# Merged self-attention and context stage: rope work last in each queue and in halves, queries projected four steps apart

**Trace summary.** One profiled execution on the slowest core, in us unless ns is written; L12 is line 12 of the kernel. 1 busy time (PEld: TensorE's weight loads), 2 busy tenths in 40 slices (PEclk: granted clock), 3 DMA queues, 4 the chain that ended last, 5 costly groups with the idle time before them and its releaser, 6 DMA issues. The chain is left out here.

```text
span 1982.8 us, 36021 instructions
## 1 busy us (share of the span) xinstructions
PE 1796.9 (91%) x12048; PEld 1335.4 (67%) x12048; DVE 1173.6 (59%) x1873; ACT 1117.9 (56%) x2844; POOL 859.7 (43%) x662
## 2 busy tenths in 40 slices
PE   4579889879898689999999999999999969999998
PEld 3367667667676467777777777777777735555555
DVE  6345555564554455545555555555456568877786
ACT  2355656556554255656556655566555456666664
POOL 0225325335234144544445444554435326666664
PEclk9679899899898899999999999999999979999999
DMA  6122212222222210201111111102010021111102
GB/s 239 41 76 91 97 59 88 92 70 77 89 75 95 87 33 22 64 11 48 37 42 42 32 42 42 42 11 63 21 42 23 0 87 42 43 42 42 42 0 86
DMA packets 101543, 113.00 MB, mean 57 GB/s; under 512 B 11969, under 2 KB 69953, under 8 KB 100801
## 3 DMA queue, kind: packets, MB, share of 16 engines
q1 hardware_dynamic: 96448, 110.18, 17.5%
q10 hardware_dynamic: 4992, 1.48, 0.3%
HBM read 87.52 MB, written 24.12 MB: 56 GB/s over the span
## 5 line engine op out<-in xcount | busy, mean ns | idle before, releaser
L1328 ACT ACTIVATE pr_x<-psX,mx_x 128x64 f32<-128x64 f32 x512 | 152.9, 325 | 220.3 <-DVE mx_x L1401 220.3
L1369 POOL TENSOR_TENSOR pr_x<-pr_x,rinv_x 128x512 f32<-128x512 f32 x64 | 66.9, 1046 | 401.7 <-DVE rinv_x L1407 401.7
L114 PE MATMUL psX<-xtx_h,wq_h 128*128 128x512 f32 x512 | 213.9, 418 | 3.9 <-issue 3.9
L1360 POOL TENSOR_TENSOR swx<-swx,sinx 128x512 f32<-128x512 f32 x128 | 173.6, 1357 | 93.7 <-ACT swx L1311 91.8
L114 PE MATMUL psX<-wo_h,ot_h 128*128 128x512 f32 x512 | 206.1, 403 | 0.0
L115 PE MATMUL psX<-xtx_l,wq_h 128*128 128x512 f32 x512 | 201.6, 394 | 0.0
L116 PE MATMUL psX<-xtx_h,wq_l 128*128 128x512 f32 x512 | 201.6, 394 | 0.0
L115 PE MATMUL psX<-wo_l,ot_h 128*128 128x512 f32 x512 | 200.2, 391 | 0.0
L116 PE MATMUL psX<-wo_h,ot_l 128*128 128x512 f32 x512 | 199.5, 390 | 0.0
L1363 POOL TENSOR_TENSOR t1x<-t1x,swx 128x512 f32<-128x512 f32 x128 | 179.8, 1405 | 18.7 <-POOL swx L1360 0.4
L1595 PE MATMUL psF<-xtf_h,wgu 128*128 128x512 f16 x448 | 173.6, 387 | 7.3 <-issue 2.8
(11 more groups left out here) (203 smaller groups left out, 4991.3 us busy)
## 6 DMA issues: line engine op xcount, KB each, us to landing
w_raw<-in_wv SPq DMA_DIRECT2D x32, 256.0 KB, 3.1
w_raw<-in_wk SPq DMA_DIRECT2D x32, 256.0 KB, 2.9
v_scratch<-v_out SPq DMA_DIRECT2D x32, 256.0 KB, 2.9
k_scratch<-k_out SPq DMA_DIRECT2D x32, 256.0 KB, 2.5
stage_x<-in_wq SPq DMA_DIRECT2D x32, 256.0 KB, 2.7
k_x<-k_scratch SPq DMA_DIRECT2D x32, 256.0 KB, 3.5
v_x<-v_scratch SPq DMA_DIRECT2D x32, 256.0 KB, 3.6
stage_x<-in_wo SPq DMA_DIRECT2D x32, 256.0 KB, 2.6
```

The source lines that it names most:

```text
L114: nc.tensor.matmul(out, wh, xh, start=first, stop=False)
L1328: last = nc.scalar.activation(pr[:, o:o + S], psS[n][:, c * S:(c + 1) * S], ACT.Exp, bias=mx[:, n * 8 + c:n * 8 + c + 1], accum_out=sums[: ...
L1360: nc.gpsimd.tensor_tensor(sw[:, o:o + GT], sw[:, o:o + GT], sinx[:, c:c + GT], ALU.mult).then_inc(s_t2.sem, 1)
```

**Starting point.**

- median of 3 runs: 1975.15 us (1974.63 to 1982.47)
- the profiled execution: 1984.56 us, span 1982.8 us
- TensorE matmul busy: 1796.9 us (91% of the span)
- VectorE busy: 1173.6 us (59%)
- ScalarE busy: 1117.9 us (56%)
- GpSimd busy: 859.7 us (43%)

**Task.**

```python
def _L0_attn_ref(hidden_states, w_qkv, b_qkv, w_dense, b_dense):
    qkv = jnp.einsum('bsh,oh->bso', hidden_states, w_qkv) + b_qkv
    qkv = qkv.reshape(B, S, N_KV, Q_PER_KV + 2, HEAD_DIM)
    q = qkv[:, :, :, :Q_PER_KV].reshape(B, S, N_HEADS, HEAD_DIM)
    k = qkv[:, :, :, Q_PER_KV]
    v = qkv[:, :, :, Q_PER_KV + 1]
...
    q = _rope(q, cos, sin)
    k = _rope(k, cos, sin)
...
    scores = jnp.einsum('bqhd,bkhd->bhqk', q, k) * SM_SCALE
    scores = jnp.where(mask[None, None], scores, jnp.finfo(scores.dtype).min)
    probs = jax.nn.softmax(scores, axis=-1)
    ctx = jnp.einsum('bhqk,bkhd->bqhd', probs, v).reshape(B, S, HIDDEN)
    out = jnp.einsum('bsh,oh->bso', ctx, w_dense) + b_dense
...
# cross-attention: its keys and values, from ctx_4096
k = (key @ Wk).reshape(nb, q_len, KVH, D).transpose(0, 2, 1, 3)
v = (value @ Wv).reshape(nb, q_len, KVH, D).transpose(0, 2, 1, 3)
k = k * cos + _rotate_half(k) * sin
...
x = x + _L0_attn_ref(_layernorm(x, axis=-1), ...)
x = x + _L0_xattn_ref(_layernorm(x, axis=-1), ctx_4096, ctx_4096, ...)
x = x + _L0_ffn_ref(_layernorm(x, axis=-1), ...)
```

**Change tried.** The table of places is changed: the key projection and the first query's are both at -6, the other queries' at -2, 2 and 6 (before: -6, -5, -3, 2, 5); v, the context's transposes, keys, values, the weights' splitting and the loads that go with them move by a step here and there. In the order within a step, `rope_hi` and `rope_lo` go from near the front to behind the evictions, `rope_lo` is cut into two halves that stand in steps 3 and 4 after the projection, `y_out` goes ahead of the other late evictions, and `y` follows `dense` directly. The change to `readers` and `last_reads` gives a list of signals in place of one, with the same waits.

```diff
--- before.py
+++ after.py
@@ -415,13 +415,13 @@
         UNITS, FIRST = 16, 6
 
         LN, LN_T = (-10, -10, -9, -8), (-10, -9, -8, -7)
-        PROJ = (-6, -5, -3, 2, 5)
+        PROJ = (-6, -6, -2, 2, 6)
         SPREAD = (-3, -1, 3, 7)
-        V, V_TURN = (-6,), (0,)
-        CT = (0, 1, 3, 5)
-        KEY = (6, 7, 8, 9, 12, 13, 14, 15)
-        VALUE = (5, 6, 7, 8, 11, 12, 14, 15)
-        SPLIT = (1, 2, 3, 4, 5, 6, 7, 8, 9, 9, 10, 10, 11, 12, 13, 14)
+        V, V_TURN = (-5,), (0,)
+        CT = (1, 3, 4, 5)
+        KEY = (7, 8, 9, 10, 12, 13, 14, 15)
+        VALUE = (5, 6, 7, 8, 12, 13, 15, 16)
+        SPLIT = (1, 2, 3, 4, 5, 6, 8, 9, 9, 10, 10, 11, 11, 12, 13, 14)
         CHUNK = [("v", 0, k) for k in range(KT)] + [("k", n) for n in range(4)]
         CHUNK += [("v", 1, k) for k in range(KT)] + [("k", n) for n in range(4, 8)]
         steps = []
@@ -444,8 +444,6 @@
             unit("softmax", 0)
             put("ln", LN)
             put("krope", KEY, 2)
-            put("rope_hi", PROJ, 2)
-            put("rope_lo", PROJ, 3)
             put("w", SPLIT)
             unit("dense_out", 17, 4)
             put("lnT_out", LN_T, 1)
@@ -456,25 +454,28 @@
             unit("score", -1)
             unit("norm", 3, 8, 2)
 
+            unit("y_out", 18, 4)
             put("v_turn_out", V_TURN, 1)
             put("cv_out", VALUE, 1)
             put("ck_out", KEY, 1)
             put("v_out", V, 1)
             put("proj_out", PROJ, 1)
-            unit("y_out", 18, 4)
+            put("rope_hi", PROJ, 2)
+            put("rope_lo", PROJ, 3)
+            put("rope_lo_rest", PROJ, 4)
             put("spread", SPREAD)
             put("cs", (1,))
 
             unit("dense", 16, 4)
+            unit("y", 17, 4)
             put("lnT", LN_T)
             put("ct", CT)
-            put("ct_next", (1, 2, 6, 6))
+            put("ct_next", (2, 4, 6, 6))
             put("v_turn", V_TURN)
             put("cv", VALUE)
             put("ck", KEY)
             put("v", V)
             put("proj", PROJ)
-            unit("y", 17, 4)
 
         USES = ("lnT", "v", "v_turn", "proj", "dense", "y", "ct", "ck", "cv")
         uses = [x for x in steps if x[0] in USES]
@@ -486,9 +487,9 @@
                 return [x for x in steps if x[2] == (1 if i < 0 else 0)]
             return steps
 
-        def readers(kind, n):
-            return {"lnT": (s_xl, n), "v": (s_v32, n), "v_turn": (s_vl, n), "proj": (s_t1, n), "dense": (s_cl, n),
-                    "y": (s_xr, n), "ct": (x_cl, n), "ck": (k_t1, n), "cv": (v_s, n)}[kind]
+        def readers(kind):
+            return {"lnT": [s_xl], "v": [s_v32], "v_turn": [s_vl], "proj": [s_t1], "dense": [s_cl],
+                    "y": [s_xr], "ct": [x_cl], "ck": [k_t1], "cv": [v_s]}[kind]
 
         class Products:
 
@@ -509,8 +510,7 @@
                 if n < 0:
                     n, turn = max(k for k in range(len(uses)) if k % 3 == n % 3), turn - 1
                 kind, event, ahead = uses[n]
-                signal, event = readers(kind, event)
-                return signal.sem, signal.at(turn + ahead, event)
+                return [(signal.sem, signal.at(turn + ahead, event)) for signal in readers(kind)]
 
         def program(eng, step, before_last=lambda: None):
 
@@ -639,7 +639,8 @@
 
             def step(i, kind, n, bank, use):
                 if kind in USES:
-                    pe.wait_ge(*bank.last_reads(use))
+                    for read, value in bank.last_reads(use):
+                        pe.wait_ge(read, value)
                 if kind == "lnT":
                     pe.wait_ge(s_xn.sem, s_xn.at(i, n))
                     for k in range(KT):
@@ -914,14 +915,15 @@
                                                    ALU.add, ALU.mult).then_inc(s_t1.sem, 1)
                     nc.vector.scalar_tensor_tensor(r3(sw[:, o:o + GT]), r3(sw[:, o:o + GT]), bias_s, b3(m["sin_a"]),
                                                    ALU.add, ALU.mult).then_inc(s_t2.sem, 1)
-                if kind == "rope_lo" and n > 0:
+                if kind in ("rope_lo", "rope_lo_rest") and n > 0:
                     o, j = 0, n - 1
                     v.wait_ge(s_rh.sem, s_rh.at(i, n))
-                    for h in range(HPG):
+                    for h in ((0, 1) if kind == "rope_lo" else (2, 3)):
                         last = nc.vector.scalar_tensor_tensor(head(qm_l, j, h), batches(t1[:, o:o + GT]),
                                                               m["hmask"][:, h:h + 1], head(qm_h, j, h),
                                                               ALU.mult, ALU.subtract)
-                    last.then_inc(s_ql.sem, 1)
+                    if kind == "rope_lo_rest":
+                        last.then_inc(s_ql.sem, 1)
                 if kind == "softmax":
                     o = (n % 2) * 512
                     p3 = psS[n % 2][:, :].rearrange("p (c k) -> p c k", k=S)
```

**Effect.** Change in run time: -0.97%.

The changed kernel takes 1957.03 us (median of 4 runs, 1956.01 to 1958.98) against 1974.89 us for the kernel before beside it (4 runs): ratio 0.9903, 95% interval [0.9877, 0.9929]. The forecast was 1957 us.

The account below looks back on a forecast made before the run. TensorE was taken to bound the merged stage, held up by late evictions from VectorE's queue order. 1975.15 less 18 us of waits gave about 1957 us, range 1935 to 1985.

Parts of the forecast that it names:

- ScalarE's order: Merged stage: the same move of rope work behind the evictions in ScalarE's queue, counted as nothing.
- VectorE's whole rope subtraction: Merged stage: holds VectorE for 4.83 us ahead of two evictions TensorE needs; the change moves it behind them.
- one half of the subtraction: VectorE's queue, merged stage: after the cut at most this, about 2.4 us, stands before the next step's evictions.
- three waits of TensorE: 100 to 640 us: cosine product 9.6 + 5.6 us, low half of transposed x 10.8; 18 of 26.0 us go.
- the wait for a projection's own eviction: TensorE, 100 to 640 us: 8.2 us for a projection's rope eviction, which stays in place; nothing counted.
- The larger term: Merged stage: a steadier TensorE may be granted more clock; held by the range, with no us in the sum.
- The rival: Masked queries land at step's end before their scores: 2 us at 16 places, 32 us back, about 1989 us; slower 0.18.

**Why the total was right and the mechanism was not.**

**The main cause.** What makes the change a gain is that ScalarE's rope work no longer stands near the front of each step: the high part of the masked queries, four copies that take about 2.6 us together, now comes behind ScalarE's evictions. With only that part put back ahead of them the changed kernel took 2004.68 us, 1.2% over the kernel before, against 1957.03 us for the whole change, 1.0% under it; from 100 to 640 us TensorE then waits 37.8 us for the evictions of the transposed probabilities, of v and of dense's transposed input, where the whole change has 13.8. With both VectorE's and ScalarE's rope work put back the gain was gone (ratio 1.0009), and with only VectorE's put back it was larger (0.9810). In these four kernels ScalarE's move is worth 2.0 to 2.2% whichever way VectorE's stands. The prediction counted ScalarE's order as nothing. That step failed, and it is the one that carries the result.

The trace of the kernel before had a sign of it. Of the 10.8 us that TensorE waits for the low half of the transposed x, 4.0 stand behind ScalarE's copies, while VectorE itself is idle, as here:

```profile
288.04 2.54 ACT L786 ACTIVATE qm_h<-t1a,small 128x512 f16<-128x512 f32 x4
291.12 0.60 ACT L762 ACTIVATE xta_h<-psA 128x512 fp32r<-128x512 f32 x1
291.75 0.69 DVE L893 TENSOR_TENSOR xta_l<-psA,xta_h 128x512 fp32r<-128x512 f32 x1 [3.83 <-ACT xta_h L762]
292.57 0.65 PE L646 MATMUL psA<-ident,v32a 128*128 128x128 f32 x4 [1.98 <-DVE xta_l L893]
```

**What this does not show.** The queues were taken apart only in the changed kernel, with the new places and the halves. In the kernel before, the four longest waits of the steady turns, 3.19 to 3.33 us each, do stand behind VectorE's whole subtraction of 3.74 to 4.83 us, as the prediction had it; ScalarE's copies for them were done earlier. How much of the gain each queue would bring in the old places, or with the subtraction whole, is open.

**In the changed kernel VectorE's order works the other way.** The prediction had VectorE's whole rope subtraction, 4.83 us ahead of two evictions, as the thing that the change takes away. With only VectorE's halves put back ahead of its evictions, and all else as changed, the kernel took 1942.40 us (ratio 0.981 to before), 15 us less than the change; by the traces all of that is TensorE's idle time in the stage (77.5 us against 93.1). With ScalarE's part first, VectorE's halves last cost about as much (ratio 1.0122 against 1.0009). An eviction on VectorE first waits for the copy of its high part on ScalarE, so work put ahead of it can fill a gap (2.20 us idle in one step of the changed kernel); put last, the half stands ahead of the next step's row maximum, and exponentials, transposes of the probabilities and the context products follow from that maximum. ScalarE's waits for it from 100 to 640 us are 92.9 us in the changed kernel and 67.6 with the halves ahead. The 4.83 us before the two evictions were real; what the prediction missed is that moving the block to the step's end moves the wait to the softmax chain. One part of the cost may be another: put last, the halves run beside more GpSimd work and take 18.2 us a steady turn, where they take 15.4 put first. No run separates the two.

**The cut matters more than was allowed.** The prediction had at most one half of the subtraction, about 2.4 us, stand before the next step's evictions. The halves took 1.40 to 3.38 us. With the cut alone undone the kernel took 1974.78 us (ratio 0.9972), and a whole subtraction of up to 5.19 us then stood ahead of the next maximum. The parts do not add up: the order alone in the old places gave 0.9931, the new places alone 0.9962, the whole 0.9903. In the new places the order brought nothing with the subtraction whole (0.9962 without it, 0.9972 with it) and 1.1% with the halves (1.0009 and 0.9903); the cut in turn paid only with the order.

**The sum.** 18 us were to come out of three waits of TensorE, 26.0 us together, for the product with the cosine and for the transposed x, both of which VectorE evicts. Between the two traces these waits fell by 8.3 us; the wait for a projection's own eviction, counted as nothing, fell by 5.8; and others grew (for a residual's eviction from 5.1 to 11.7 us). Idle time of TensorE in the merged stage fell by 12.2 us in all. Of that 7.9 us lie before the first turn, which the prediction did not look at, and where the new places alone already bring 5.7; 5.2 in the first turn; and only 3.0 in the two steady turns together (the second and third full turns of the loop). The larger term, 15.7 us of shorter busy time for the same matmuls, was named in the prediction and priced at nothing: the granted clock in the steady turns rose from 0.89 and 0.90 to 0.96. The traces differ by 28 us, the medians by 18, since the profiled execution of before was a long one. That the forecast met the median to a tenth of a microsecond is chance.

**The clock.** TensorE is granted one of two levels, 1.2 or 2.4 GHz (0.50 and 1.00 in the rows). In the kernel before, after a wait of 3.19 us, a 512-column matmul was issued every 0.43 us once the first was through:

```profile
499.21 0.76 PE L114 MATMUL psA<-ctx_h,wkx_h 128*128 128x512 f32 x1 [3.19 <-DVE t1k L981]
499.77 0.63 PE L115 MATMUL psA<-ctx_l,wkx_h 128*128 128x512 f32 x1
500.19 0.63 PE L116 MATMUL psA<-ctx_h,wkx_l 128*128 128x512 f32 x1
```

Its granted clock over these 4 us is 0.50:

```profile
499.00:503.00 4.00, 3.79 (x9) 3.05 (x10) 2.57 (x4) 0.65 (x2) 2.52 (x2) 0.50 0.05 20
```

In the changed kernel, after a wait of 2.67 us, one was issued every 0.23 us, again from the second on:

```profile
441.33 0.50 PE L114 MATMUL psA<-xta_h,wv_h 128*128 128x512 f32 x1 [2.67 <-DVE t1k L983]
441.67 0.40 PE L115 MATMUL psA<-xta_l,wv_h 128*128 128x512 f32 x1
441.90 0.39 PE L116 MATMUL psA<-xta_h,wv_l 128*128 128x512 f32 x1
```

Here it is 1.00:

```profile
441.00:445.00 4.00, 3.67 (x38) 2.96 (x40) 1.68 (x3) 3.91 (x8) 1.58 (x2) 1.00 0.45 131
```

The two steady turns of before have four waits of 3.19 to 3.33 us; the clock was 1.00 in the microsecond before each and 0.50 in the two after it; those of the changed kernel have none over 2.67 us. But it is no rule that a shorter wait is safe: after the same wait of 2.15 us the clock stood at 1.00 in one steady turn of the changed kernel and at 0.50 in the next. The link from shorter waits to the higher clock is thus seen beside the change, not isolated by a run.

**The rival.** Waits for the masked queries, which now land at the end of the step before their scores, were priced at up to 32 us. They did appear, 3 waits of 4.8 us in all and up to 3.1 us each, where there were none; with VectorE's halves put back ahead of its evictions they were gone. The direction was right, the size a seventh. A better guess at the other side would have been the row maximum behind the same halves.

**Open.** How the gain of ScalarE's move splits among the evictions that it frees was not traced step by step. The shift of y in the order was not tried alone, nor either queue's order in the old places.

**What to carry to other kernels.**

Where an eviction is a copy on one engine and a subtraction on the next, ask of each queue alone what a block of side work is put ahead of: on the engine that acts first it delays the evictions, on the one that waits it may fill a gap. Work "last in the step" stands ahead of the next step's first instruction, so look at what chain that one begins before moving anything there, and try the queues' parts of such a move one by one. And compare TensorE's busy time for the same matmuls in a stage, not only its waits: here more than half of the difference between the traces was matmuls run at a higher granted clock.

**What the runs showed of the hardware.**

The same four VectorE subtractions, same shapes, take from 2.73 to 4.83 us in the kernel before, and longer when GpSimd works beside them. VectorE in the kernel before:

```profile
369.08 2.73 DVE L921 SCALAR_TENSOR_TENSOR qm_l<-t1a,small,qm_h 128x512 f16<-128x512 f32 x4
```

GpSimd beside the slowest of them, 4.83 us from 349.29 on; beside the 2.73 us it ran nothing (its last before ended at 367.5 us, the next began at 371.87):

```profile
349.25 1.29 POOL L865 TENSOR_TENSOR wkx_l<-w_raw,wkx_h 128x512 fp32r<-128x512 f32 x1 [1.42 <-ACT wkx_h L817]
350.96 1.29 POOL L870 TENSOR_TENSOR swk<-swk,csx 128x512 f32<-128x512 f32 x1 [0.42 <-ACT swk L829]
```

The excess is 2.10 us beside 2.58 us of GpSimd work. Beside a single GpSimd instruction they took 3.74 to 3.77 us (five cases), and that instruction itself 1.56 to 1.88 us, where each of the two above took 1.29. The Trainium skill, page "SBUF — State Buffer", section "SBUF: two separate sides", says that a VectorE instruction with two SBUF inputs shares a pair of ports with GpSimd instructions that read SBUF, and that the one which starts second is blocked fully. The subtraction reads two SBUF tiles, and the rows agree that each engine slows the other; which of the two was blocked at a time they do not show.

It also shows in VectorE's load. The changed kernel's VectorE is busy for 82.9 us in each steady turn, and for 80.0 with the halves put back ahead of its evictions. The rope subtraction's low parts make up 2.8 of these 2.9 us (18.2 and 15.4), for the same instructions.
